# Tree signs moved to VectorE, one power for batch 0, two last sums through TensorE and ScalarE, hand-placed table loads

### What is the reference?

```python
# x: (16, 750, 192)
xs = every second row of each 128-row segment         # 64 tokens per segment, 384 tokens per batch
h  = softmax(xs @ xs.T / sqrt(192)) @ xs              # within a segment
# linear attention, 12 heads of 16: softmax(q) over channels, softmax(k) over tokens
h  = h + attention(layernorm(h))
# fast feed-forward: 21 nodes, 11 steps down a tree
def ffn(y):
    logits = y @ W_in.T
    idx = 0; coeff[0] += gelu(0)
    for _ in range(10):
        l = logits[idx]
        idx = min(2 * idx + 1 + (l > 0), 20)
        coeff[idx] += gelu(l)
    return coeff @ W_out
out = h + ffn(layernorm(h))
```

### What was edited?

- Signs: the two comparisons of a batch's logits with zero (`is_le`, `is_gt`) go from GpSimd to VectorE (`signs`). GpSimd keeps the two products of tree levels.
- Batch 0's three variances get one eps addition and one power instead of two of each (`DEVIATIONS`).
- For tile 2 of batch 0 and tile 1 of batch 1 (`COPIED`) TensorE adds h2 itself, by a product with the identity ahead of the leaf product, and ScalarE copies the sum out of PSUM. VectorE adds the other four.
- `add_attention` is split in two, the router logits and the channels, and VectorE's order from there on is new; the sums of tiles 0 and 1 of batch 0 stand ahead of batch 1's `weight_leaves`.
- ScalarE's tables are loaded by two written instructions: Exp at the start of its program, Gelu after batch 0's queries by channel.
- TensorE: 6 warm-up products instead of 10 after the attention, none instead of 2 between coefficients and leaves; all leaves of batch 0 now precede batch 1's coefficient transposes.

```diff
--- before.py
+++ after.py
@@ -39,8 +39,10 @@
     XD = D + LEAVES
     QVR = 2 * D + LEAVES
     SCALE = float(D) ** -0.5
-    TREE_STEPS = 4
+    TREE_STEPS = 2
     PARTS = (slice(0, NT - 1), slice(NT - 1, NT))
+    DEVIATIONS = ((slice(0, NT),), PARTS)
+    COPIED = ((0, NT - 1), (1, 1))
 
     ctx = ExitStack()
     with ctx:
@@ -205,9 +207,15 @@
         out_done, h2_router_done, h2_done = sem("out_done"), sem("h2_router_done"), sem("h2_done")
 
         stats2_done, moments2_done, var2_done, rstd2_done = sem("stats2_done"), sem("moments2_done"), sem("var2_done"), sem("rstd2_done")
-        tree_step, left_done, paths_done, gelu_done, coef_done = sem("tree_step"), sem("left_done"), sem("paths_done"), sem("gelu_done"), sem("coef_done")
-        coef_t_done, coef_t_copied, ffn_done, result_done, stored = (
-            sem("coef_t_done"), sem("coef_t_copied"), sem("ffn_done"), sem("result_done"), sem("stored"))
+        signs_done, tree_step, left_done, paths_done, gelu_done, coef_done = sem("signs_done"), sem("tree_step"), sem("left_done"), sem("paths_done"), sem("gelu_done"), sem("coef_done")
+        coef_t_done, coef_t_copied, ffn_done, result_done, result_copied, stored = (
+            sem("coef_t_done"), sem("coef_t_copied"), sem("ffn_done"), sem("result_done"), sem("result_copied"), sem("stored"))
+
+        def deviations_before(b, t):
+            return sum(len(DEVIATIONS[i]) for i in range(b)) + sum(part.start <= t for part in DEVIATIONS[b])
+
+        def added_before(b, t):
+            return sum((i, j) not in COPIED for i in range(NB) for j in range(NT) if (i, j) < (b, t))
 
         def half(s):
             return slice(s * SEGTOK, (s + 1) * SEGTOK)
@@ -248,11 +256,13 @@
             sp.dma_start(wp_ext[:, :, 0:D], wp_t_in).then_inc(wp_t_loaded, 16)
             sp.dma_start(w_out[:, :], w_out_leaf).then_inc(w_out_loaded, 16)
 
-            sp.wait_ge(result_done, NT)
+            sp.wait_ge(result_done, added_before(1, 0))
+            sp.wait_ge(result_copied, 1)
             sp.dma_start(out[:, 0, :, :], result[0][:, :, :]).then_inc(stored, 16)
-            sp.wait_ge(result_done, 2 * NT - 1)
+            sp.wait_ge(result_done, added_before(1, NT - 1))
+            sp.wait_ge(result_copied, 2)
             sp.dma_start(out[:, 1, 0:NT - 1, :], result[1][:, 0:NT - 1, :]).then_inc(stored, 16)
-            sp.wait_ge(result_done, 2 * NT)
+            sp.wait_ge(result_done, added_before(NB, 0))
             sp.dma_start(out[:, 1, NT - 1, :], result[1][:, NT - 1, :]).then_inc(stored, 16)
             sp.wait_ge(stored, 16 * 3)
 
@@ -294,17 +304,13 @@
 
             def tree(b):
 
-                def step(k, instruction):
+                def step(n, instruction):
                     instruction.then_inc(tree_step, 1)
-                    pool.wait_ge(tree_step, b * TREE_STEPS + k)
-
-                ways, signs = pairs(paths[b], 0, 20), pairs(h2[b][:, :, D:XD], 0, 20)
-                pool.wait_ge(h2_router_done, NT * (b + 1))
-                nc.gpsimd.tensor_scalar(ways[:, :, :, 0], signs[:, :, :, 0], 0.0, None, ALU.is_le).then_inc(tree_step, 1)
-                step(2, nc.gpsimd.tensor_scalar(ways[:, :, :, 1], signs[:, :, :, 1], 0.0, None, ALU.is_gt))
-
-                step(3, nc.gpsimd.tensor_tensor(pairs(paths[b], 2, 6), pairs(paths[b], 2, 6), twice(paths[b][:, :, 0:2]), ALU.mult))
-                step(4, nc.gpsimd.tensor_tensor(pairs(paths[b], 6, 14), pairs(paths[b], 6, 14), twice(paths[b][:, :, 2:6]), ALU.mult))
+                    pool.wait_ge(tree_step, b * TREE_STEPS + n)
+
+                pool.wait_ge(signs_done, 2 * (b + 1))
+                step(1, nc.gpsimd.tensor_tensor(pairs(paths[b], 2, 6), pairs(paths[b], 2, 6), twice(paths[b][:, :, 0:2]), ALU.mult))
+                step(2, nc.gpsimd.tensor_tensor(pairs(paths[b], 6, 14), pairs(paths[b], 6, 14), twice(paths[b][:, :, 2:6]), ALU.mult))
 
 
             def first_deviations(b, t):
@@ -314,8 +320,8 @@
                 nc.gpsimd.tensor_tensor(rstd1[b][:, t:t + 1], var1[b][:, t:t + 1], minus_half[:, t:t + 1], ALU.pow).then_inc(rstd1_done, 1)
 
             def second_deviations(b, part):
-                tiles = PARTS[part]
-                pool.wait_ge(var2_done, len(PARTS) * b + part + 1)
+                tiles = DEVIATIONS[b][part]
+                pool.wait_ge(var2_done, deviations_before(b, tiles.start))
                 nc.gpsimd.tensor_tensor(rstd2[b][:, tiles], var2[b][:, tiles], minus_half[:, tiles], ALU.pow).then_inc(rstd2_done, 1)
 
             second_weights_low()
@@ -329,7 +335,6 @@
             normalise(1)
             tree(0)
             second_deviations(0, 0)
-            second_deviations(0, 1)
             tree(1)
             second_deviations(1, 0)
             second_deviations(1, 1)
@@ -410,12 +415,17 @@
 
             def gelus(b, t):
 
-                act.wait_ge(rstd2_done, len(PARTS) * b + (2 if t == NT - 1 else 1))
+                act.wait_ge(rstd2_done, deviations_before(b, t))
                 nc.scalar.activation(gelu[b][:, t, :], h2[b][:, t, D:XD], ACT.Gelu, scale=rstd2[b][:, t:t + 1]).then_inc(gelu_done, 1)
 
             def coefficients(b, part):
                 act.wait_ge(coef_t_done, len(PARTS) * b + part + 1)
                 nc.scalar.activation(coef_t[b][0:coef_t_ps(b, part).shape[0], part, :], coef_t_ps(b, part), ACT.Copy).then_inc(coef_t_copied, 1)
+
+            def copy_result(b, t):
+
+                act.wait_ge(ffn_done, NT * b + t + 1)
+                nc.scalar.activation(result[b][:, t, :], bank(FFN_BANKS[b][t])[:, 0:D], ACT.Copy).then_inc(result_copied, 1)
 
             def project_router():
                 act.wait_ge(wp_router_done, 1)
@@ -423,6 +433,7 @@
                 for g in range(2):
                     nc.scalar.activation(wp_ext[0:CH + 1 - g, g, D:XD], wp_router_ps[0:CH + 1 - g, g, :], ACT.Copy).then_inc(wp_ready, 1)
 
+            nc.scalar.preload_act_table(ACT.Exp)
             exponentials(0)
             round_weights(0)
             blocks(0)
@@ -469,6 +480,7 @@
             query_exponentials(1)
             queries_by_channel(0, 0)
             queries_by_channel(0, 1)
+            nc.scalar.preload_act_table(ACT.Gelu)
             queries_by_channel(1, 0)
             queries_by_channel(1, 1)
             gelus(0, 0)
@@ -479,8 +491,10 @@
             gelus(1, 1)
             coefficients(0, 1)
             gelus(1, 2)
+            copy_result(*COPIED[0])
             coefficients(1, 0)
             coefficients(1, 1)
+            copy_result(*COPIED[1])
 
         @block.vector
         def _(dve):
@@ -600,12 +614,16 @@
                 dve.wait_ge(rstd1_done, NT * (b + 1))
                 nc.vector.reciprocal(std1[b][:, :], rstd1[b][:, :]).then_inc(std1_done, 1)
 
-            def add_attention(b, t):
+            def add_router(b, t):
 
                 dve.wait_ge(std1_done, b + 1)
                 dve.wait_ge(out_done, NT * b + t + 1)
                 nc.vector.scalar_tensor_tensor(h2[b][:, t, D:XD], vr_tok[b][:, t, D:XD], std1[b][:, t:t + 1],
                                                bank(OUT_BANKS[b][t])[:, D:XD], ALU.mult, ALU.add).then_inc(h2_router_done, 1)
+
+            def add_attention(b, t):
+
+                dve.wait_ge(out_done, NT * b + t + 1)
                 nc.vector.tensor_tensor(h2[b][:, t, 0:D], bank(OUT_BANKS[b][t])[:, 0:D], h[b][:, t, :], ALU.add).then_inc(h2_done, 1)
 
             def second_statistics(b, t):
@@ -616,8 +634,15 @@
                 dve.wait_ge(stats2_done, NT * b + t + 1)
                 nc.vector.bn_aggr(moments2[b][:, t, :], stats2[b][:, t, :]).then_inc(moments2_done, 1)
 
+            def signs(b):
+
+                ways, logits = pairs(paths[b], 0, 20), pairs(h2[b][:, :, D:XD], 0, 20)
+                dve.wait_ge(h2_router_done, NT * (b + 1))
+                nc.vector.tensor_scalar(ways[:, :, :, 0], logits[:, :, :, 0], 0.0, None, ALU.is_le).then_inc(signs_done, 1)
+                nc.vector.tensor_scalar(ways[:, :, :, 1], logits[:, :, :, 1], 0.0, None, ALU.is_gt).then_inc(signs_done, 1)
+
             def second_variances(b, part):
-                tiles = PARTS[part]
+                tiles = DEVIATIONS[b][part]
                 dve.wait_ge(moments2_done, NT * b + tiles.stop)
                 nc.vector.tensor_scalar(var2[b][:, tiles], moments2[b][:, tiles, 1], EPS, None, ALU.add).then_inc(var2_done, 1)
 
@@ -723,44 +748,49 @@
             mask_heads(1)
             query_reciprocals(1)
             normalise_first_heads(1)
+            add_router(0, 0)
             add_attention(0, 0)
+            add_router(0, 1)
             add_attention(0, 1)
             second_statistics(0, 0)
             mix_heads(1)
             second_statistics(0, 1)
+            add_router(0, 2)
+            signs(0)
             add_attention(0, 2)
             second_moments(0, 0)
             second_moments(0, 1)
             second_statistics(0, 2)
+            second_moments(0, 2)
+            add_router(1, 0)
```

(39 more changed lines are left out.)

### What did one profiled run look like?

One profiled execution on the slowest core, in us unless ns is written; L12 is line 12 of the kernel. 1 busy time (PEld: TensorE's weight loads), 2 busy tenths in 40 slices (PEclk: granted clock), 3 DMA queues, 4 the chain that ended last, 5 costly groups with the idle time before them and its releaser, 6 DMA issues.

```text
span 49.6 us, 1123 instructions; the slowest of 8 cores (47.8 to 49.6 us)
## 1 busy us (share of the span) xinstructions
PE 42.9 (86%) x254; PEld 33.0 (67%) x254; DVE 32.1 (65%) x130; ACT 24.0 (48%) x67; POOL 14.9 (30%) x40
## 2 busy tenths in 40 slices
PE   0488993899999998999999999999999999599700
PEld 0213820599699885988999999989987974145300
DVE  0730082062679289999999959529978999657610
ACT  0000029466679368401989899793034009682200
POOL 1788400002907500570000520000520688760000
PEclk9999999999999999999999999999999999999955
DMA  0298799999500000000000000000000000000083
GB/s 0 45 199 100 183 307 218 249 310 290 132 9 0 13 7 0 7 0 0 0 0 0 0 0 0 0 0 0 13 0 7 0 0 7 0 0 0 33 317 125
DMA packets 2502, 3.19 MB, mean 64 GB/s; under 512 B 240, under 2 KB 1792, under 8 KB 2496
## 3 DMA queue, kind: packets, MB, share of 16 engines
q1 hardware_dynamic: 2464, 3.10, 23.1%
q0 software_dynamic: 32, 0.02, 0.9%
HBM read 2.53 MB, written 0.59 MB: 63 GB/s over the span
## 4 chain that ended last, share of the span: by engine, by line
PE 65%; issue 8%; DMA 7%; DVE 5%; ACT 4%; POOL 3%; SPq 1%; DVEq 0%; POOLq 0%; ACTq 0%
PE psum L872 13%; PE psum L813 9%; PE psum L854 7%; DMA x_ch<-x_ch_dram 7%; PE psum L777 5%; PE psum L919 5%; PE psum L889 4%; PE psum L938 3%; PE psum L785 3%; PE psum L897 3%; PE psum L907 3%; ACT L342 3%; PE psum L802 2%; PE psum L879 2%; PE psum L928 2%
## 5 line engine op out<-in xcount | busy, mean ns | idle before, releaser
L943 PE MATMUL psum<-warm 128*128 128x512 bf16 x20 | 6.8, 476 | 1.9 <-DVE warm L487 1.9
L872 PE MATMUL psum<-w_hi,yt 128*128 128x416 f32 x18 | 5.8, 377 | 0.2 <-DVE yt L554 0.2
L231 POOL TENSOR_TENSOR q_norm<-q_exp,q_rsum 128x288 f32<-128x288 f32 x2 | 1.9, 956 | 12.0 <-DVE q_rsum L577 12.0
L919 PE MATMUL psum<-mix,q_ch 97*128 97x224 f32 (+1 forms) x24 | 5.1, 356 | 0.0
L314 POOL TENSOR_TENSOR rstd<-var,minus_half 128x1 f32<-128x1 f32 x6 | 3.2, 544 | 5.5 <-DVE var L535 5.4
L813 PE MATMUL psum<-x_tok,seg_pt 128*128 128x193 f32 x12 | 4.8, 552 | 0.0
L342 ACT ACT_TABLE_LOAD x1 | 1.3, 1283 | 7.1 <-DVE seg_p L517 7.1
L943 PEld LDWEIGHTS psum<-warm 128*128 128x128 bf16 x20 | 2.0, 107 | 4.0 <-issue 2.7
L919 PEld LDWEIGHTS psum<-mix,q_ch 97*128 97x128 f32 (+1 forms) x24 | 4.3, 190 | 0.3 <-issue 0.3
L777 PEld LDWEIGHTS psum<-x_ch 96*64 96x64 f32 x48 | 3.0, 219 | 2.1 <-issue 2.1
L872 PE MATMUL psum<-w_lo,yt 128*128 128x416 f32 x12 | 4.3, 359 | 0.0
(11 more groups left out here) (101 smaller groups left out, 100.1 us busy)
## 6 DMA issues: line engine op xcount, KB each, us to landing
w_raw<-w_qkv_dram SPq DMA_DIRECT2D x2, 304.0 KB, 6.2
x_tok<-x_tok_dram SPq DMA_DIRECT2D x2, 288.0 KB, 6.5
rest_raw<-w_rest_dram SPq DMA_DIRECT2D x1, 304.0 KB, 7.2
x_ch<-x_ch_dram SPq DMA_DIRECT2D x1, 288.0 KB, 5.2
out<-result SPq DMA_DIRECT2D x1, 288.0 KB, 2.2
x_ch<-x_ch_dram SPq DMA_DIRECT2D x1, 192.0 KB, 3.3
out<-result SPq DMA_DIRECT2D x1, 192.0 KB, 1.9
wp_ext<-wp_t_dram SPq DMA_DIRECT2D x1, 168.0 KB, 6.6
```

Source lines behind the costliest of these rows:

```text
L231: return vec.tensor_tensor(by_head(q_norm[b][:, :, half_heads]), by_head(q_exp[b][:, :, half_heads]), q_rsum[b][:, :, g * GH:(g + 1) * GH] ...
L872: last = nc.tensor.matmul(qv_ps(b, t), yt[b][:, c, t * P:(t + 1) * P], w[:, a, 0:QVR], start=(i == 0), stop=(i == len(passes) - 1))
L919: last = nc.tensor.matmul(bank(OUT_BANKS[b][t])[:, 0:XD], q_ch[b][0:k, g, t * P:(t + 1) * P], mix[b][0:k, g, :], start=(g == 0), stop=(g = ...
L943: nc.tensor.matmul(bank(free_bank), warm[:, 0:P], warm[:, :], start=True, stop=True)
```

### How fast was the old version?

| | us |
|---|---|
| time, median of 3 (51.35 to 52.33) | 51.37 |
| span of the profiled execution (slowest core; others 47.8 to 49.5) | 49.6 |
| TensorE busy | 42.9 (86%) |
| VectorE busy | 32.1 (65%) |
| ScalarE busy | 24.0 (48%) |
| GpSimd busy | 14.9 (30%) |

### Faster or slower?

Change in run time: +1.8%.

| | before | changed |
|---|---|---|
| time, median of 4 runs each, us | 51.36 | 52.2 (52.01 to 52.56) |
| span of the profiled execution, us | 49.6 | 50.7 |
| spans of the eight cores, us | 47.8 to 49.6 | 48.6 to 50.7 |
| mean granted clock of the cores | 0.964 to 1.000 | 0.881 to 0.952 |

The ratio is 1.0177, with a 95% interval of 1.0116 to 1.0237: the changed kernel is slower by 0.84 us in the medians, and the time lies above the forecast range. Runs in which the cores of one die were slower together, at a lower granted clock, are left out of all ratios here; the others are called the kept runs, medians are over all runs unless they say otherwise, and where too few runs were kept, no ratio is given.

A forecast was written before the change was run, and what follows sets the result against it. The prediction took ScalarE's late table load at the start and the tail's VectorE work to bound the kernel: 0.5 us gained in front, 0.2 us lost in the tail, net -0.3 us, so 51.1 us, range 50.3 to 51.7 us.

The forecast's parts named there:

- The signs on VectorE: Tail: four sign operations (about 0.12 us each) and stalls of about 0.2 us per pair put batch 0's weighting near 43.3, not 42.89 us.
- Batch 1's weighting behind two sums of batch 0: Tail, VectorE: batch 1's weighting (44.43 us before) stands behind two sums needing the leaf products; 0.3 to 1 us lost.
- The net of the tail: From batch 0's Gelus to the last sums: losses and returns together cost 0.2 us.
- The return by the shared last sums: End of the tail: the last sums, shared between VectorE and ScalarE, give back about 0.3 us.
- The clock: TensorE before the last leaf products: fewer warm-up products let its clock fall; no separate size given.
- the way to the other side: Tail: VectorE's order holds batch 1's weighting a full 1 us and TensorE's clock falls, giving 51.7 us; no separate chance given.
- The Exp table off the chain: Front: loading ScalarE's table (1.28 us) ahead of its wait starts transposes about 0.95 us sooner; 0.5 us gained.
- the cap on the gain: Front: the router's product needs wp_nat, landed at 13.9 us; TensorE came to it at about 14.5 us, limiting gain to 0.5 us.
- The Gelu table and the powers: Tail: batch 0's Gelus ready about 1.3 us sooner, VectorE waited only 0.46 us; batch 1's powers start about as before, nothing won.

### Why was the prediction wrong?

The forecast was 51.1 us, slightly faster; measured were 52.2 us against 51.36, a ratio of 1.018 (1.012 to 1.024). The main cause is VectorE's work after the attention, which the change made longer and reordered, and TensorE's clock, which fell behind the gaps that this and the fewer warm-up products left. From VectorE's third router sum of batch 0 to the issue of the last store it took 9.34 us before and 10.28 us after at full clock, and 10.8 to 10.95 us on the six of eight cores whose clock had fallen to 1.2 GHz (granted clock 0.50). On the slowest core this stretch, the tail, took 1.61 us more, and the router sum came 0.38 us sooner.

- **The signs on VectorE.** Said to bring the multiplication of batch 0's tree paths with its Gelus (its weighting) some 0.4 us later, by four operations and two stalls. Its own terms (four of 0.12 us, two of 0.2 us, one variance saved, a wait of 0.46 us gone) give somewhat less, about 0.3 us with that variance put at 0.15 us. The mechanism was right and the size small: the stretch from the router sum to that weighting grew from 4.67 to 5.17 us. With the signs alone back on GpSimd it is 4.57 us and the whole tail 0.60 us shorter, at a ratio of 1.004 (0.997 to 1.011) to the kernel before.
- **Batch 1's weighting behind two sums of batch 0.** Said to lose 0.3 to 1 us. The sums wait for leaf products that wait for batch 0's weighting, so the distance between the two weightings grew from 1.54 to 2.36 us, by 0.82 us, which lies in that range, on top of the 0.5 us above: 1.32 us in all, which does not. With these two sums alone put back behind the weighting, the tail was 0.47 us shorter at full clock and the ratio 1.0065 (0.9997 to 1.0133).
- **The net of the tail, said to be 0.2 us lost.** This is the step that failed. With the forecast's own terms it is 0.4 to 1.1 us lost if the signs and the two sums add up, and 0 to 0.7 us if the first is part of the second (0.3 to 1 us, less 0.3 us returned); 0.2 us takes them as one of 0.5 us. They added up: 0.50 and 0.82 us, and the tail was 0.94 us longer at full clock. The return by the shared last sums, put at 0.3 us, was 0.22 us behind the last leaf group, with another 0.15 us ahead of it.
- **The clock.** Fewer warm-up products and a falling clock were named only as the way to the other side, and 51.7 us for that left the clock about 0.1 us beside a full 1 us of order. On six of eight cores it was the case: on the slowest core the kernel left TensorE idle for 1.16 us before the first coefficient transposes, and kept it busy for 0.22 of the microsecond from 42 us, where it had been 0.75, and the granted clock was 0.50 when the last leaf products began. That group then took 1.61 instead of 0.88 us, and the tail 0.55 to 0.67 us more. With seven more warm-up products it took 0.88 us on all cores, and the tail 10.38 us.
- **The Exp table off the chain, said to give 0.5 us.** The 1.28 us load did leave the chain on all cores, but the gain did not reach the time: the two loads alone gave a ratio of 0.999 (0.993 to 1.005). The Trainium skill, page "ScalarE: Activation LUTs", section "What ACT_TABLE_LOAD costs", has about 1283 ns for the load; the trace before agrees, 1283 ns. The step that failed is the cap on the gain: it was put at the transfer of wp_nat, landing at 13.9 us, and read on one core, on which TensorE came to the router's product at 14.29 us and not at 14.5, which leaves 0.4 us. A nearer limit is w_raw: ScalarE rounds it ahead of the copies that the segment values need, so with the loads alone it waited up to 3.29 us for the transfer and TensorE 0.87 to 2.59 us on all eight cores; wp_nat held TensorE on two of them. In the profiled execution of the changed kernel the slowest core passed on 0.38 us (37.84 against 38.22 us at the router sum); with the loads alone it passed on nothing (38.28 us).
- **The Gelu table and the powers.** Said to bring nothing at the end, and this held: with the loads alone batch 0's weighting came 0.39 us sooner and batch 1's no sooner. The powers of batch 1 were said to start about as before; they started 5.03 us after the router sum instead of 4.73, and it was not they that bound.

With the signs, the two sums and the warm-up products undone together the tail was 9.50 us and the median 51.64 us beside 51.76. So these three are nearly the whole loss in the tail. The times follow the tail less closely, for two reasons that the runs show. The kernel before took 51.36 us beside the changed kernel and 51.8 us beside the variants, so their times compare only with it. And the front gave back less in other executions: with order and warm-up products undone the tail was 10.00 us, but the router sum of the last core came at 38.53 us instead of 37.84, and the execution took 52.14 us. What stays open is the share that TensorE's clock between 10 and 19 us has in that. It fell there on all eight cores of the profiled execution with more warm-up products, and no run held it with all else equal. Putting ScalarE's seg_pt copies ahead of the rounding of w_raw wasn't tried.

### What carries over to other kernels?

Where an engine is full, an operation moved onto it costs its own time and the stall for the result that it reads: here two operations of 0.16 and 0.18 us put 0.37 us more between two sums. Before a product-dependent sum is placed ahead of work of the other batch, follow what it waits for through every engine; here its delay came on top of the one ahead of it (0.50 and 0.82 us) and did not overlap with it. Before a load is taken off the chain, look for the next transfer in that engine's order: here the wait moved there, and the idle time that it left on TensorE went with a lower clock on six of eight cores, against one before.

### What did the runs show of the hardware that was not expected?

The clock fell with no long silence of TensorE ahead of it: in the changed kernel the longest gap between 41 and 46 us was 1.16 us, and two of eight cores with the same gaps kept full clock through the last products. In the front, with the tables loaded ahead, it fell on six cores with idle times of 0.87 to 2.59 us ahead of the segment values and not on the other two (0.92 and 1.49 us). So an identical program on eight cores gave tails of 10.28 and of 10.95 us in one execution.
